# Grouped attention: scores from the queries and keys of each head, on the row halves of TensorE

**Profiler page.** How to read it: one execution, slowest core, us unless ns; L and a number is a source line. 1 busy time by engine, 2 the same in 40 slices (tenths; PEclk the granted TensorE clock), 3 DMA queues, 4 the chain that set the end, 5 groups by cost and what they waited for, 6 DMA issues and landing times. The chain is left out here.

```text
span 5285.1 us, 83408 instructions
## 1 busy us (share of the span) xinstructions
PE 4743.3 (90%) x29848; PEld 3522.9 (67%) x29848; DVE 3856.2 (73%) x5212; ACT 3187.4 (60%) x4815; POOL 2611.7 (49%) x1723
## 2 busy tenths in 40 slices
PE   6999999999977899699999969775999999999987
PEld 5777777777756677456666659554777777777766
DVE  5898898889874333567776646335988899898874
ACT  5777777777752445356665620234777777777762
POOL 3777777777751322111111142002777777777761
PEclk9999999999988999799999979997999999999998
DMA  1000000000000000222222200111000000000000
GB/s 53 7 1 7 7 1 7 7 7 1 1 17 16 12 0 0 50 40 44 44 49 41 30 34 0 66 44 37 2 6 7 7 1 7 7 7 1 1 4 29
DMA packets 34995, 92.96 MB, mean 18 GB/s; under 512 B 12896, under 2 KB 22368, under 8 KB 33504
## 3 DMA queue, kind: packets, MB, share of 16 engines
q1 hardware_dynamic: 34656, 88.47, 7.5%
HBM read 55.80 MB, written 2.10 MB: 11 GB/s over the span
## 5 line engine op out<-in xcount | busy, mean ns | idle before, releaser
L736 POOL TENSOR_TENSOR L_attn_sums<-L_attn_sums,L_attn_probs 128x1024 f32<-128x1024 f32 x512 | 1226.5, 2396 | 93.1 <-POOL L_attn_sums L736 70.0
L1010 ACT ACTIVATE L_attn_probs<-L_attn_ps_s,L_attn_bias_now 128x512 f32<-128x512 f32 x1664 | 1103.7, 688 | 122.0 <-PE L_attn_ps_s L773 101.6
L914 DVE TENSOR_TENSOR L_attn_ps_x<-L_attn_probs,L_attn_ps_x 128x512 f32<-128x512 f32 x1408 | 979.0, 695 | 156.5 <-ACT L_attn_probs L1010 112.5
L926 DVE TENSOR_TENSOR L_attn_probs<-L_attn_probs,L_attn_ps_x 128x3072 f32<-128x3072 f32 (+2 forms) x384 | 933.6, 2459 | 86.0 <-PE L_attn_ps_x L822 86.0
L1016 ACT ACTIVATE L_attn_probs<-L_attn_probs 128x3072 f32<-128x3072 f32 (+2 forms) x384 | 775.2, 2052 | 141.5 <-DVE L_attn_probs L926 138.3
L809 PE MATMUL L_attn_ps_u<-L_attn_probs,L_attn_v_sb 128*64 128x256 f32 (+1 forms) x6656 | 776.3, 384 | 0.0
L771 PE MATMUL L_attn_ps_s<-L_attn_g_hi,L_attn_ctx_hi 128*128 128x512 f32 x1664 | 712.7, 428 | 43.8 <-ACT L_attn_probs L1010 40.6
L1536 ACT ACTIVATE L_cross_probsT<-L_cross_ps_st 128x512 f32<-128x512 f32 (+1 forms) x832 | 491.9, 597 | 339.2 <-PE L_cross_ps_st L1280 321.1
L773 PE MATMUL L_attn_ps_s<-L_attn_g_hi,L_attn_ctx_lo 128*128 128x512 f32 x1664 | 665.6, 400 | 0.0
L772 PE MATMUL L_attn_ps_s<-L_attn_g_lo,L_attn_ctx_hi 128*128 128x512 f32 x1664 | 665.0, 400 | 0.0
L1418 DVE TENSOR_REDUCE L_cross_part<-L_cross_ps_s 128x1 f32<-128x804 f32 x512 | 497.3, 992 | 212.5 <-PE L_cross_ps_s L1267 210.0
(11 more groups left out here) (285 smaller groups left out, 9000.5 us busy)
## 6 DMA issues: line engine op xcount, KB each, us to landing
L_cross_kx<-A SPq DMA_DIRECT2D x256, 100.5 KB, 2.8
L_attn_ctx_in<-in_ctxT SPq DMA_DIRECT2D x16, 804.0 KB, 4.3
memory_ctx<-in_ctx SPq DMA_DIRECT2D x8, 832.0 KB, 5.9
Bw<-in_ctxT SPq DMA_DIRECT2D x8, 804.0 KB, 4.6
memory_ctxT<-in_ctxT SPq DMA_DIRECT2D x8, 804.0 KB, 4.3
A<-in_L_mlp_w SPq DMA_DIRECT2D x4, 1024.0 KB, 5.9
X<-in_x SPq DMA_DIRECT2D x1, 2048.0 KB, 8.3
L_norm_wq<-in_L_w_wq SPq DMA_DIRECT2D x2, 1024.0 KB, 7.8
```

The lines of the kernel that those rows point to most:

```text
L736: pool.tensor_tensor(both, both, p[:, k:k + 2, :], ALU.add).then_inc(added_up, 1)
L914: dve.tensor_tensor(high[:, :] if k == KT - 1 else ps_x[:, :], tile, ps_x[:, :], ALU.max).then_inc(maxed, 1)
L926: dve.tensor_tensor(s, s, ps_x[:, :].unsqueeze(1).to_broadcast([P, count, W]), ALU.subtract).then_inc(shifted, 1)
L1010: act.activation(probs[j % 2][:, k, :], ps_s[(KT * j + k) % 4][:, :], ACT.Identity, bias=bias_now[:, k:k + 1]).then_inc(taken, 1)
```

**Timings so far.**

- median of 3 runs: 5294.84 us
- span of the profiled execution: 5285.1 us
- PE busy: 4743.3 us (90%), 29848 matmuls
- DVE busy: 3856.2 us (73%)
- ACT busy: 3187.4 us (60%)
- POOL busy: 2611.7 us (49%)
- running maxima `L914` into `ps_x`: 1408 of 695 ns
- score tiles to SBUF `L1010`: 1664 of 688 ns

**Computes.**

```python
# layers 0 and 3; HEADS = 16, DIM_HEAD = 64
qn = layernorm(x, ln_q_g, ln_q_b)
q = qn @ Wq * scale                      # scale = 64 ** -0.5
k, v = jnp.split(media @ Wkv, 2, axis=-1)
q, k, v = (split_heads(q), split_heads(k), split_heads(v))
sim = jnp.einsum('bhid,bhjd->bhij', q, k)
sim = jnp.where(media_mask[:, None, None, :], sim, neg_inf)
attn = jax.nn.softmax(sim, axis=-1)
out = jnp.einsum('bhij,bhjd->bhid', attn, v)
x = x + jnp.tanh(attn_gate) * (out.transpose(0, 2, 1, 3).reshape(x.shape[0], x.shape[1], INNER) @ Wo)
# then a feed-forward block; layers 1 and 2 are other attentions
```

**Change tried.** Scores are formed from queries and keys of 64 channels. Two heads fill 128 partitions, so the keys of both heads for a whole batch are one product of 128 x 1608 in four chunks of 402 columns (`make_k`), and the queries one product of 128 x 256 (`make_q`). Both are split into high and low on ACT and DVE. A score tile is then three terms for each head, with contraction over 64 rows, head 0 on rows 0 to 63 and head 1 on rows 64 to 127, each head into a PSUM bank of its own. Score tiles go in pairs through two places of two banks, where there were four places of one bank, and the keys' chunks use the same banks. `GatedWeights` loads the weights into `A` and scales the query part on DVE; its matmuls are gone. ACT's and DVE's order changes to hold the new splits; ACT takes the first exponential ahead of a copy of values.

```diff
-    def tensor(self, pe):                                 
-        pe.wait_ge(self.loaded, 32)
-        for n, (h0, f) in enumerate(self.groups):
-            if n >= 4:
-                pe.wait_ge(self.copied, n - 3)
-            for i in range(4):
-                ins = pe.matmul(self.prod[n % 4][:, i * C:(i + 1) * C], self.wq[:, h0 + i, f * P:(f + 1) * P],
-                                self.wk[:, h0 + i, :], start=True, stop=True)
-            ins.then_inc(self.made, 1)
+        dve.tensor_scalar(flat_a[:, 0:2 * 8 * P], flat_a[:, 0:2 * 8 * P], self.scale, None, ALU.mult)
...
-    FILLS_IN_LOOP = [{2: (0, 0), 5: (0, 1), 8: (0, 2)}, {8: (0, 6)}, {8: (1, 3)}, {}, {8: (2, 3)}, {}, {8: (3, 3)}, {}]
+    PAIRS = [range(k, min(k + 2, KT)) for k in range(0, KT, 2)]
+    NP = len(PAIRS)
+    def pair_place(J, m):
+        return ps_s[(NP * J + m) % 2]
+    FILLS_IN_LOOP = [{1: (0, 0), 2: (0, 1), 4: (0, 2)}, {4: (0, 6)}, {4: (1, 3)}, {}, {4: (2, 3)}, {}, {4: (3, 3)}, {}]
...
-        ps_s = [ph.ps(f"ps_s{i}", [P, BANK]) for i in range(4)]
+        ps_s = [ph.ps(f"ps_s{i}", [P, HG, BANK]) for i in range(2)]
...
-            def scores(j, k):
-                keys = slice(k * P, (k + 1) * P)
-                out = ps_s[(KT * j + k) % 4][:, :]
-                pe.matmul(out, ctx_hi[:, keys], g_hi[:, :], start=True, stop=False)
-                pe.matmul(out, ctx_hi[:, keys], g_lo[:, :], start=False, stop=False)
-                pe.matmul(out, ctx_lo[:, keys], g_hi[:, :], start=False, stop=True).then_inc(scored, 1)
+            def scores(J, m):
+                out = pair_place(J, m)
+                for k in PAIRS[m]:
+                    keys = slice(k * P, (k + 1) * P)
+                    cols = slice(k % 2 * Q, (k % 2 + 1) * Q)
+                    terms = ((k_hi, q_hi), (k_hi, q_lo), (k_lo, q_hi))
+                    for n, (key, query) in enumerate(terms):
+                        for i in range(HG):
+                            rows = slice(i * width, (i + 1) * width)
+                            ins = pe.matmul(out[:, i, cols], key[rows, keys], query[rows, :], start=(n == 0),
+                                            stop=(n == len(terms) - 1))
+                ins.then_inc(scored, 1)
...
+            def make_k(b, J, j, c):
...
+                at = slice(c * CHUNK, (c + 1) * CHUNK)
+                out = ps_s[c // 2][:, c % 2, 0:CHUNK]
+                pe.matmul(out, wqk_hi[:, 2, :], ctx_hi[:, at], start=True, stop=False)
+                pe.matmul(out, wqk_hi[:, 2, :], ctx_lo[:, at], start=False, stop=False)
+                pe.matmul(out, wqk_lo[:, 2, :], ctx_hi[:, at], start=False, stop=True).then_inc(k_made, 1)
+            def make_q(b, J, j):
...
+                steps = [(w, x, f) for w, x in ((wqk_hi, x_hi), (wqk_hi, x_lo), (wqk_lo, x_hi)) for f in range(2)]
+                for n, (w, x, f) in enumerate(steps):
+                    ins = pe.matmul(ps_m[:, 0:Q], w[:, f, :], x[:, f, :], start=(n == 0), stop=(n == len(steps) - 1))
+                ins.then_inc(q_made, 1)
...
                 turn_tops(J)                                # PE, behind a slot's scores
-                ahead = []
-                if fills:
-                    make_v(b, fills.pop(0))
...
+                if not ending:
+                    for c in range(2):
+                        make_k(b + (j + 1) // NJ, J + 1, (j + 1) % NJ, c)
+                spread_tops(J)
+                if not ending:
+                    for c in range(2, 4):
+                        make_k(b + (j + 1) // NJ, J + 1, (j + 1) % NJ, c)
                     if finishing:
                         pe.wait_ge(x_added, J - 1)
+                    make_q(b + (j + 1) // NJ, J + 1, (j + 1) % NJ)
+                for f in range(2):
+                    if fills:
+                        make_v(b, fills.pop(0))
...
+            def k_low(J, c):                                # DVE
+                at = slice(c * CHUNK, (c + 1) * CHUNK)
+                dve.wait_ge(k_hi_ready, 4 * J + c + 1)
+                dve.tensor_tensor(k_lo[:, at], ps_s[c // 2][:, c % 2, 0:CHUNK], k_hi[:, at].bitcast(F32),
+                                  ALU.subtract).then_inc(k_ready, 1)
...
                 highest(J)
+                if not ending:
+                    for c in range(2):
+                        k_low(J + 1, c)
                 shift(J, j, 0)
                 if not ending:
-                    g_low(J + 1)
+                    for c in range(2, 4):
+                        k_low(J + 1, c)
+                    q_low(J + 1)
                 shift(J, j, 1)
                 shift(J, j, 2)
...
             def take_scores(b, J, j, k):                    # ACT
-                act.wait_ge(scored, KT * J + k + 1)
-                act.activation(probs[j % 2][:, k, :], ps_s[(KT * j + k) % 4][:, :], ACT.Identity,
+                act.wait_ge(scored, NP * J + k // 2 + 1)
+                act.activation(probs[j % 2][:, k, :].rearrange("p (i q) -> p i q", i=HG),
+                               pair_place(J, k // 2)[:, :, k % 2 * Q:(k % 2 + 1) * Q], ACT.Identity,
                                bias=bias_now[:, k:k + 1]).then_inc(taken, 1)
...
+                if not ending:
+                    for c in range(2):
+                        k_high(J + 1, c)
+                if not ending:
+                    for c in range(2, 4):
+                        k_high(J + 1, c)
+                    q_high(J + 1)
                 if FILLS_BEHIND[j]:
                     take_v(b, FILLS_BEHIND[j][0])
-                if not ending:
-                    g_high(J + 1)
+                exponential(J, j, 0)
                 if FILLS_BEHIND[j]:
                     take_v(b, FILLS_BEHIND[j][1])
-                for n in range(NG):
+                for n in range(1, NG):
                     exponential(J, j, n)
```

More of the change, by code:

```diff
@@ L156, with __init__ @@
 class GatedWeights:
-    def __init__(self, ph, st, io, name, heads, width, scale, gate):
+    def __init__(self, ph, st, io, name, scale, gate):
         self.st, self.io, self.name, self.scale, self.gate = st, io, name, scale, gate
-        self.wq = ph.sb("wq", [width, heads, D])
-        self.wk = ph.sb("wk", [width, heads, C])
         self.g = ph.sb("g", [P, 2])
-        self.prod = [ph.ps(f"prod{i}", [P, BANK]) for i in range(4)]
         self.loaded = ph.sem("wq_wk_loaded")
@@ L168, in __init__ @@
         self.gate_ready = ph.sem("gate_ready")
-        self.made = ph.sem("products_made")
-        self.copied = ph.sem("products_copied")
-        self.groups = [(h, f) for h in range(0, heads, 4) for f in range(2)]
     def load(self, sp):
         st, io, name = self.st, self.io, self.name
-        sp.dma_start(self.wq[:, :, :], io[f"{name}_wq"]).then_inc(self.loaded, 16)
-        sp.dma_start(self.wk[:, :, :], io[f"{name}_wk"]).then_inc(self.loaded, 16)
+        flat_a = st.A[:, :, :].rearrange("p a c -> p (a c)")
+        sp.dma_start(flat_a[:, 0:2 * 8 * P], io[f"{name}_wq"].rearrange("p f c -> p (f c)")).then_inc(self.loaded, 16)
+        sp.dma_start(flat_a[:, 2 * 8 * P:3 * 8 * P], io[f"{name}_wk"]).then_inc(self.loaded, 16)
         sp.dma_start(self.g[:, 0:1], io[self.gate].to_broadcast([P, 1])).then_inc(self.wo_loaded, 16)
@@ L183, in tensor @@
     def tensor(self, pe):
-        pe.wait_ge(self.loaded, 32)
-        for n, (h0, f) in enumerate(self.groups):
-            if n >= 4:
-                pe.wait_ge(self.copied, n - 3)
-            for i in range(4):
-                ins = pe.matmul(self.prod[n % 4][:, i * C:(i + 1) * C], self.wq[:, h0 + i, f * P:(f + 1) * P],
-                                self.wk[:, h0 + i, :], start=True, stop=True)
-            ins.then_inc(self.made, 1)
+        pass
     def scalar(self, act):
[L194 to L197, removed]
         act.wait_ge(self.wo_loaded, 48)
@@ L654, in grouped_attention_phase @@
         ctx_ready = ph.sem("ctx_ready")
-        g_made = ph.sem("g_made")
-        g_hi_ready = ph.sem("g_hi_ready")
-        g_ready = ph.sem("g_ready")
+        k_made = ph.sem("k_made")
+        k_hi_ready = ph.sem("k_hi_ready")
+        k_ready = ph.sem("k_ready")
+        q_made = ph.sem("q_made")
+        q_hi_ready = ph.sem("q_hi_ready")
+        q_ready = ph.sem("q_ready")
         scored = ph.sem("scored")
@@ L716, in split_x, with split_wqk @@
                 split(x_hi[:, :, :], x_lo[:, :, :], st.XT[:, :, bass.ts(b, Q)], x_ready, done)
-            def split_a(j, done):
-                split(a_hi[:, :, :], a_lo[:, :, :], st.A[:, :, j * HG * C:(j + 1) * HG * C], a_ready, done)
+            def split_wqk(j, done):
+                split(wqk_hi[:, :, :], wqk_lo[:, :, :], wqk[:, :, j * P:(j + 1) * P], wqk_ready, done)
             def split_wv(i, done):
@@ L845, in slot @@
                 fills_in_loop = FILLS_IN_LOOP[j]
[L846 to L853, removed]
+                pe.wait_ge(k_ready, 4 * (J + 1))
+                pe.wait_ge(q_ready, J + 1)
+                for m in range(NP):
```

(49 more changed lines are left out.)

76 lines of the change are left out of this document (31 added, 45 removed).

**Estimate beforehand.** The prediction took a loop between DVE and ACT to end each attention slot, with every engine nearly full. It summed 5295 us, +190 us for 128 slots and -28 us before attention to 5457, said as 5455 us, range 5350 to 5560.

**After the run.** The kernel now needs 3.0% more time.

The changed kernel takes 5455.89 us (median of 4 runs, 5453.41 to 5464.68) against 5297.07 us for the kernel before: a ratio of 1.030, 95% interval 1.0286 to 1.0315. It is slower, by 159 us.

The account below looks back on a forecast made before the run.

Parts of the forecast that it names:

- The total: Whole kernel: 5295 + 190 - 28 = 5457, said as 5455 us, range 5350 to 5560, chance 0.88 slower.
- +190 us: Grouped-attention stage: net +1.5 us a slot, times 128 slots.
- The failed step: DVE in each attention slot: splitting four key chunks and the queries adds +2.0 us on the path, only 0.1 to 0.2 hidden.
- the extra TensorE work: PE in each slot: making keys adds 12 matmuls of 402 columns, about 2.3 us, less 0.7 us for the smaller query product.
- The other way that was named: Attention slots: PE's queue order sets the slot, splits fall into DVE's waits, slot 0.3 us shorter, 5229 us; faster chance 0.09.
- The row halves: Score matmuls on PE: 78 of 256 columns take some 4.6 us a slot if together, near 9 us if kept apart.
- What the score loop gives back: Score loop of each slot: the faster PE gives back about 0.4 us, since ACT and DVE then pace it.
- Ahead of attention: Before attention: the weight products go, 14.0 us in each of two layers, -28 us.

**Why the time came out as predicted, and which step did not hold.**

The cause of the loss. Making keys for each pair of heads, in each slot (one batch and two heads), lengthened the stretch of a slot behind its last running maximum, and the cheaper scores gave less back inside the score loop. From the reduction of the maxima to the next first maximum the kernel before took 11.74 and 11.64 us in two neighbouring slots, the changed one 13.85 and 13.44 us (+1.95 us on average); the score loop went from 11.10 and 10.43 to 10.18 and 10.17 us (-0.6 us). The mean slot grew from 22.99 to 24.5 us. What ends last in that stretch is TensorE's queue: key products, query product, two value products with a wait of 0.69 us between them, the product with the values, the sums, the next scores. From the last maximum to the sums it took 9.6 us and now takes 11.7 us. With the key products taken out of it, VectorE's and ScalarE's key work left in and matmuls added in the loop to hold the clock, the stretch took 12.68 and 12.45 us in two neighbouring slots at full clock where the changed kernel has 13.85 and 13.44: the key products alone are 1.0 to 1.2 us of the growth. With only the wait between the value products taken out, and every instruction kept, the slots at full clock went from 24.03 and 23.61 to 23.41 and 23.20 us; with only the sums moved forward in the queue (ahead of the last tiles of the product with the values) the kernel took 5399.7 us instead of 5455.9 us.

Point by point:

- The total. Predicted 5455 us (5350 to 5560), slower with a chance of 0.88; measured 5455.9 us. The sum held as a sum: +190 us was forecast for the 128 slots, and from the first to the last reduction of maxima the two layers grew by 97.3 and 93.5 us. One of its steps had the wrong owner, and that the total still agreed to 1 us is luck.
- The failed step: VectorE's splits of the four key chunks and of the queries were put on the path, at +2.0 us a slot. The work is there (VectorE's busy time went from 20.2 to 21.95 us in a full-clock slot), but it was not what ended last. With VectorE's key splits left out the kernel took 5434.7 us, with seven of a batch's eight slots at most 0.1 us shorter; the reciprocal's wait for the sums rose from 36 to 102 us in a stretch of 1,100 us. VectorE's work hid in waits that it had before (0.76 us for the spread maxima, 0.34 us for the sums): without its new wait of 1.08 us for the sums the stretch would be 12.8 us in one slot (an estimate, 13.85 - 1.08), 1.0 us more than before, where the prediction let 0.1 to 0.2 us hide. The other 1.1 us are TensorE's queue. The prediction counted the extra TensorE work and left it as harmless ("anything from 3 us shorter to 1.5 us longer"), but it sits behind the last maximum, where it counts, while the saving sat in the score loop, where TensorE now idles. That TensorE's queue made the stretch 2.1 us longer there, just what had been put down to VectorE, is chance.
- The other way that was named: TensorE's queue order sets the slot and the splits fall into waits, so that the slot gets 0.3 us shorter. The first half of it is what happened. It took TensorE's work to shrink as a whole, but the part in the queue that counts grew by 2.1 us.
- The row halves. The prediction left open whether they overlap. They do: 39 pairs start 0.12 us apart, 4.6 us a slot instead of 9.1 us. The Trainium skill, "TensorE: Matmul & The Clock Gate", Part 3, says that matmuls smaller than the array, each given its own tile of it, run concurrently; the trace agrees, at two matmuls per 0.12 us.
- What the score loop gives back. Predicted 0.4 us, measured 0.26 to 0.92 us. ScalarE's copies (0.70 us each, 13 a slot) and VectorE's maxima then take up most of the 10.2 us of the loop. The Trainium skill, "TensorEngine Tiling (Array Packing)", section "PSUM Bottleneck", says that tiling speeds up TensorE but not the copying out of PSUM; the trace agrees: 688 ns for a score tile before, 697 ns after. The overlap still was worth having: with one head's matmuls placed ahead of the other's the kernel took 5511.4 us instead of 5455.9 us.
- Ahead of attention. Predicted -28 us for the weight products, 14 us in each layer. The norm stages became 13.3 and 14.4 us shorter, but the first slot has four key products and their splits to wait for: 2.8 and 2.1 us of it were given back. The net is -23 us. With the 190.8 us of the slots that makes +168 us. The medians differ by 159 us and the two traced executions by 178 us; of the latter, 10 us lie between the two grouped attentions, which the change leaves alone.
- What the prediction did not see: the granted clock. The changed kernel leaves TensorE idle for 3.73 us at the end of a batch, and the next slot then runs at 0.89 to 0.90 (26.3 us) in most batches. The kernel before had one such slot in each batch too (27.0 us at 0.94), and over the whole run both kernels have 0.95, so this is a small part of the loss. It became the main effect as soon as more TensorE work was taken out: without the key products the kernel took 5574.5 us, at a granted clock of 0.87 in the stage.
- What stays open: the 0.8 to 1.0 us of the stretch that stay without the key products. With no key work at all, and matmuls added in the loop to hold the clock, the stretch was still 12.69 and 12.27 us where the kernel before had 11.73 and 11.64; the value products that were moved out of the gap ahead of the spread maxima are the likely cause (the wait between them alone is 0.69 us), but no run put them back.

**What to carry to other kernels.**

Place a saving and a cost before adding them up. Here 4.5 us of TensorE work went from the score loop, where TensorE then waits for ScalarE and for the last maximum, and 2.2 us of key products came into the queue behind the last maximum, where they held up the sums and the next scores. When two chains run side by side and end within about 1 us of each other, removing work from the one that ends first gives nothing: look at what its time turned into, a wait named in the profile (here 36 us that became 102 us), and shorten the one waited for. And leaving TensorE work out made this kernel 119 us slower, at a granted clock of 0.87 in place of 0.99, so an experiment that leaves matmuls out needs the granted clock beside its time.

**What the runs showed of the hardware that was not expected.**

Removing matmuls slowed the kernel. The windows from 500 to 800 us show a granted clock of 0.99 in the changed kernel and 0.87 without its key products, and the same 40 matmuls took 4.54 and 6.32 us. Both levels appear inside one slot: value matmuls start 0.12 us apart at 2.4 GHz and 0.21 us apart at 1.2 GHz. Ahead of the fall TensorE had idled. In the run without key products it was 1.88 us for the last maximum and 0.78 us for the reduced maxima right behind:

```profile
776.29 0.66 PE L830 MATMUL L_attn_ps_x<-ident,L_attn_high 128*128 128x128 f32 x4 [1.88 <-DVE L_attn_high L922]
777.73 1.11 PE L836 MATMUL L_attn_ps_x<-L_attn_ident_r,L_attn_tops 128*128 128x128 f32 x4 [0.78 <-DVE L_attn_tops L926]
```

The changed kernel idles as long for the last maximum (1.87 us in the slot shown above) but has key products in place of the second wait, and it stays at 1.00. It falls behind an idle time of 3.73 us at the end of a batch:

```profile
827.31 1.11 PE L827 MATMUL L_attn_ps_x<-ident,L_attn_high 128*128 128x128 f32 x4 [3.73 <-DVE L_attn_high L924]
```

The Trainium skill, "TensorE: Matmul & The Clock Gate", section "Why this matters for your kernels", advises against long idle gaps between bursts of matmuls because the clock drops to its half rate; the trace agrees for the 3.73 us. In the run without key products the fall came with two shorter waits, of 1.88 and 0.78 us. Adding 42 matmuls a slot to the loop of that kernel brought it from 5574.5 to 5428.8 us.

The two row halves behave like two streams. With six matmuls of head 0 in the program ahead of six of head 1, the 12 matmuls show as 9 records, the middle three double. The records do not name the head; the operands fit the first three of head 1 beside the last three of head 0. And two row-half matmuls of 256 columns, each with a weight load of its own, start every 0.12 us, the distance at which the full-array matmuls of 256 columns of the value products start one by one in the same slot.
